# Reordering the VectorE, ScalarE and GpSimd instruction streams of two attention layers

## The chip, the cores and the metric

The kernel runs on one core of one Trainium2 chip. The metric is device time in microseconds (us). The kernel before takes 1339.58 us, the median of 3 runs (1339.39 to 1341.69).

## The reference, cut to what matters

Four graph layers are applied to x (32 graphs of 256 nodes with 256 features), all in float32, each followed by a residual addition and a layer norm: `x = layernorm(x + layer(x))`. Layers 1 and 3 are masked attention with 8 heads of 32 features:

```python
q, k, v = split_heads(h @ Wq.T + bq), split_heads(h @ Wk.T + bk), split_heads(h @ Wv.T + bv)
scores = einsum('bhqd,bhkd->bhqk', q, k) / sqrt(32)      # masked by adj == 0
attn = softmax(scores, axis=-1)
out = einsum('bhqk,bhkd->bhqd', attn, v) reshaped to (b, n, 256), then @ Wo.T + bo
```

Layer 0 is a message passing step, layer 2 a graph attention with one head. The change touches only layers 1 and 3.

## The kernel before, in words

One graph is one unit of work. Every engine has its own instruction list, written out by hand, and engines meet only at counting semaphores. For each layer `run_layers` calls `step(g)` on each engine for g = -2 to 35; a step is called a round here. In round g the engines work on graph g and also on its neighbours: `g+1` and `g+2` are being prepared, `g-1` and `g-2` are being finished. Rounds 6 to 27 are a hardware loop whose body is two rounds, so it runs 11 times and comes back to its head 10 times per layer; the other rounds are unrolled. Nothing plans the order: what stands first in a step is issued first, and an instruction that waits holds everything behind it on its engine.

A product in float32 is made from a high and a low part: ScalarE copies the high part of a transposed tile out of PSUM, VectorE (or GpSimd) subtracts it to get the low part, and TensorE multiplies three pairs (`three_pass`, line 243).

TensorE in attention round g (from line 817): q of g+1 (needs `xt_high` and `xt_low` of g+1), transpose of head 0's probabilities (line 762), the second half of the weighted sum of g-1 (line 779), transpose of head 1, transpose of the repeated reciprocals of g-1 (line 798), scores of g's heads 4 to 7 (line 742), transpose of head 2, k of g+1, head 3, v of g+1, head 4, first half of the weighted sum of g, head 5, transpose of x of g+2 (line 411), scores of g+1's heads 0 to 3 (line 742), head 6, output projection of g-1, head 7. The scores of heads 0 to 3 and of heads 4 to 7 share four banks, so each half waits for the maxima of the other half.

VectorE takes, per head, the masked maximum (line 977), then copies the transposed probabilities of the even heads out of PSUM (line 987); ScalarE does the exponentials (line 897, each with a sum) and copies the odd heads (line 907). VectorE also adds the residual (`y_sum`, line 1023), makes layer norm statistics (`dve_stats`, lines 442 and 450), copies k (line 964), makes the low part of x (`dve_xt_low`, line 424), takes the reciprocals of the softmax sums (`recip_sums`, line 992) and scales the attention output (`normalize_o`, line 998). ScalarE copies q and v (lines 878, 885), the transposed reciprocals (line 913), the high part of o (line 919) and of x (line 419). GpSimd spreads the reciprocals over the features (`recip_rows`, line 672), adds the bias to the residual (line 503), does the end of the layer norm (lines 457, 461, 469) and the low part of o (line 680). SyncE issues, per round, the load of graph g+3 (it waits for the residual of g+1, whose buffer it takes) and then the store of g-2. `y_sum` of a graph waits for the layer norm output of the graph in front of it.

The waits that the prediction follows are these:

```python
pe.wait_ge(S["xt_low"], g.count(1, 1))                    # q of g
dve.wait_ge(S["scores_ps"], g.count(2, h // HG + 1))      # masked_max(g, h)
dve.wait_ge(S["pt_ps"], g.count(H, h + 1))                # pt_even(g, h)
pe.wait_ge(S["recip_rep_ready"], g.count(1, 1))           # transpose_recip(g)
act.wait_ge(S["o_ready"], g.count(1, 1))                  # o_high(g): after normalize_o(g)
wait(dve, S["out_ready"], g.count())                      # y_sum(g)
```

Of the kernel before, what the change touches and what calls it, by code (L numbers as in the profile page):

```python
# [21 lines left out]
B, N, D = 32, 256, 256  # L22
# [82 lines left out]
def graph_layers_kernel(nc, x, adj, L0_W, L0_b, L1_Wq, L1_bq, L1_Wk, L1_bk, L1_Wv, L1_bv, L1_Wo, L1_bo,  # L105
# [3 lines left out]
    with ctx:  # L109
# [508 lines left out]
        class Attention(Layer):  # L618
# [44 lines left out]
            def gpsimd(self, pool):  # L663
                S = self.s

                def recip_rows(g):
                    pool.wait_ge(S["recip_ready"], g.count(1, 1))
                    wait(pool, S["recip_t_ps"], g.count())
                    part(pool)
                    r = recip[:].rearrange("p (h q) -> p h q", q=NT)  # L670
                    for qt in range(NT):
                        last = nc.gpsimd.tensor_scalar(recip_rep[:, qt].rearrange("p (h d) -> p h d", h=H),  # L672
                                                       r[:, :, qt:qt + 1].to_broadcast([P, H, DH]),
                                                       defined[:, qt:qt + 1], 1.0, ALU.mult, ALU.mult)
                    last.then_inc(S["recip_rep_ready"], 1)

                def o_low(g):
                    pool.wait_ge(S["o_high"], g.count(1, 1))
                    part(pool)
                    nc.gpsimd.tensor_tensor(o_parts[LOW][:].rearrange("p t n -> p (t n)"),  # L680
                                            o_t[:].rearrange("p t n -> p (t n)"),
                                            o_parts[HIGH][:].bitcast(F32).rearrange("p t n -> p (t n)"),
                                            ALU.subtract).then_inc(S["o_low"], 1)

                def step(g):
                    if g.has(-1):
                        recip_rows(g + -1)
                    if g.has(1):
                        self.pool_residual(pool, g + 1, [bias_o[self.L][:]] * NT)
                    if g.has(-2):  # L690
                        self.pool_rstd(pool, g + -2)
                    if g.has(-2) and not g.is_number(B + 1):
                        self.pool_normalize(pool, g + -2)
                    if g.has(-1) and not g.is_number(B):
                        o_low(g + -1)
                return step

            def tensor(self, pe):
# [172 lines left out]
            def scalar(self, act):  # L871
# [49 lines left out]
                def step(g):  # L921
# [9 lines left out]
                    if now:  # L931
                        exps(g, 2)
                        pt_odd(g, 1)
                    if before:
                        recip_t_copy(g + -1)
                    if now:
                        exps(g, 3)
                    if before:
                        o_high(g + -1)
                    if now:  # L940
                        exps(g, 4)
                        pt_odd(g, 3)
                        exps(g, 5)
                    if after:
                        v_copy(g + 1)
                    if now:
                        exps(g, 6)
                        pt_odd(g, 5)
                    if g.has(2):
                        self.act_xt_high(act, g + 2, S["v_ps"])  # L950
                    if now:
                        exps(g, 7)
                    if g.is_number(B - 1):
                        pt_odd(g, 7)
                return step

            def vector(self, dve):
# [31 lines left out]
                def recip_sums(g):  # L989
                    dve.wait_ge(S["exp_ready"], g.count(H, H))  # L990
                    wait(dve, S["recip_rep_ready"], g.count())
                    nc.vector.reciprocal(recip[:], sums[:, g.par, :]).then_inc(S["recip_ready"], 1)  # L992
# [33 lines left out]
                def step(g):  # L1026
# [3 lines left out]
                        masked_max(g, 1)  # L1030
                    if now:
                        masked_max(g, 2)
                        masked_max(g, 3)
                    if g.has(-2):
                        y_sum(g + -2)
                    if now:
                        pt_even(g, 0)
                    if g.has(-2):
                        self.dve_stats(dve, g + -2)
                    if g.is_number(B + 1):  # L1040
                        last_normalize(g + -2)
                    if before:
                        normalize_o(g + -1)
                    if g.is_number(B):
                        last_o_low(g + -1)
                    if now:
                        masked_max(g, 4)
                        pt_even(g, 2)
                        masked_max(g, 5)
                        masked_max(g, 6)  # L1050
                        masked_max(g, 7)
                    if after:
                        k_copy(g + 1)
                    if now:
                        pt_even(g, 4)
                    if g.has(2):
                        self.dve_xt_low(dve, g + 2)
                    if after and not g.is_number(-1):
                        masked_max(g + 1, 0)
                    if now:  # L1060
                        pt_even(g, 6)
                        recip_sums(g)
                    if after and not g.is_number(-1):
                        masked_max(g + 1, 1)
                return step


# [315 lines left out]
```

## Time and profile before

| what | value |
|---|---|
| median of the runs | 1339.58 us |
| profiled execution, device time | 1339.07 us |
| its span in the trace | 1336.8 us |
| TensorE matmul busy | 1299.2 us, 97% of the span |
| ScalarE busy | 1053.0 us, 79% |
| VectorE busy | 1041.3 us, 78% |
| GpSimd busy | 580.3 us, 43% |

The busy share is that of the whole span. The two attention layers fill about 184 to 672 us and 846 us to the end; the profile page's 40 slices show TensorE at nine tenths or more in nearly all of them and its clock at the full level. The profiled execution lasts 2.3 us longer than its span: that much lies around the span. Line numbers such as L977 are lines of the kernel before.

### The profile page before, as it was taken

Reading aid. Unit: us, or ns where it says so; the run is one execution under the profiler, and the core shown is the slowest. Engines: PE = TensorE matmul, PEld = TensorE weight load, DVE = VectorE, ACT = ScalarE, POOL = GpSimd, SP = SyncE. Lnnn points to the kernel's source line nnn. Section 1 sums busy time; section 2 is a strip of 40 time slices with the busy share of each in tenths; the row PEclk is TensorE's granted clock in tenths of the full one; section 3 lists DMA queues with packets and bytes.
Section 4 is the critical chain, followed back from the end, with each engine's and each line's share of the span. In section 5 each row is a group of like instructions: output and inputs, shape, how many; then the busy total and the mean of one; then the engine's idle time right before and its main releaser. Section 6 shows DMA issues by size and latency. Waiting matters only on the chain.

```text
span 1336.8 us, 39989 instructions
## 1 busy us (share of the span) xinstructions
PE 1299.2 (97%) x11984; PEld 1098.1 (82%) x11984; DVE 1041.3 (78%) x3847; ACT 1053.0 (79%) x3187; POOL 580.3 (43%) x906
## 2 busy tenths in 40 slices
PE   7999999999999999999899999899999999999996
PEld 6888878888888888888689888788888888888885
DVE  5788867787878787777789998587877778777875
ACT  3444458888888888888767877688888888888885
POOL 3455523454445444544423333244445444544443
PEclk9999999999999999999999999999999999999999
DMA  4233310100010101010022222101010101010000
GB/s 147 98 116 115 102 72 25 41 36 37 31 39 31 39 31 39 31 39 25 34 96 108 97 109 88 49 26 41 33 39 31 39 31 38 33 39 31 32 25 33
DMA packets 50745, 71.84 MB, mean 54 GB/s; under 512 B 6000, under 2 KB 26096, under 8 KB 50672
## 3 DMA queue, kind: packets, MB, share of 16 engines
q1 hardware_dynamic: 50672, 70.93, 14.9%
q8 instruction: 38, 0.62, 0.2%
q14 instruction: 35, 0.29, 0.1%
HBM read 12.20 MB, written 8.39 MB: 15 GB/s over the span
## 4 chain that ended last, share of the span: by engine, by line
PE 84%; DVE 7%; issue 4%; ACT 2%; DMA 1%; DVEq 1%; POOL 1%; SPq 0%; POOLq 0%; ACTq 0%
PE ps L243 38%; PE ps L762 19%; PE ps L742 10%; PE ps L779 9%; PE ps L411 3%; PE ps L798 2%; PE ps L1145 2%; DVE stats L442 1%; DVE probs L1227 1%; DVE probs_t L1284 1%; ACT probs L897 1%; DVE probs_t L1238 1%; DMA x_res<-in_L_gnn_Wo 0%; DVE mean_var L450 0%; DMA x_in<-x_res 0%
## 5 line engine op out<-in xcount | busy, mean ns | idle before, releaser
L897 ACT ACTIVATE probs<-probs,neg_max 128x256 f32<-128x256 f32 x1024 | 509.5, 502 | 32.4 <-DVE neg_max L977 32.2
L977 DVE CUSTOM_DVE_ANT_0 probs<-ps,mask 128x256 f32<-128x256 f32 x1024 | 367.9, 416 | 8.8 <-PE ps L742 8.4
L762 PE MATMUL ps<-ident,probs 128*128 128x128 f32 x2048 | 321.7, 280 | 10.3 <-ACT probs L897 6.0
L762 PEld LDWEIGHTS ps<-ident,probs 128*128 128x128 f32 x2048 | 224.6, 140 | 107.6 <-issue 61.2
L672 POOL TENSOR_SCALAR recip_rep<-recip,defined 128x256 f32<-128x256 f32 x128 | 59.5, 475 | 371.0 <-DVE recip L992 371.0
L907 ACT ACTIVATE probs_t<-ps 128x512 f32<-128x512 f32 x256 | 153.0, 598 | 78.8 <-PE ps L762 78.8
L897 ACT ACTIVATION_READ_ACCUMULATOR probs<-probs,neg_max 128x1 f32 x1024 | 197.4, 193 | 0.0
L987 DVE COPY probs_t<-ps 128x512 f32<-128x512 f32 x256 | 175.6, 686 | 8.3 <-PE ps L762 6.2
L424 DVE TENSOR_TENSOR xt_l<-ps,xt_h 128x512 fp32r<-128x512 f32 x96 | 66.1, 689 | 134.9 <-ACT xt_h L419 134.9
L457 POOL TENSOR_SCALAR var_eps<-mean_var 128x2 f32<-128x2 f32 x128 | 24.5, 191 | 309.1 <-DVE mean_var L450 309.1
L469 POOL TENSOR_SCALAR y_out<-y_sb,mean_var,rstd 128x256 f32<-128x256 f32 x124 | 150.8, 1221 | 16.2 <-POOL rstd L461 16.2
L742 PE MATMUL ps<-k_sb,q_sb 32*128 32x256 f32 x2048 | 146.7, 400 | 0.7 <-DVE probs_t L1284 0.4
L779 PE MATMUL ps<-probs_t,v_sb 128*32 128x256 f32 x2048 | 137.0, 385 | 0.0
L742 PEld LDWEIGHTS ps<-k_sb,q_sb 32*128 32x128 f32 x2048 | 92.7, 184 | 24.9 <-issue 21.0
L461 POOL TENSOR_TENSOR rstd<-var_eps,minus_half 128x2 f32<-128x2 f32 x128 | 90.9, 710 | 10.8 <-POOL var_eps L457 0.3
L998 DVE TENSOR_TENSOR o_t<-ps,recip_t 128x512 f32<-128x512 f32 x64 | 44.3, 692 | 62.5 <-ACT recip_t L913 46.5
L503 POOL TENSOR_TENSOR x_res<-x_in,bias_o 128x256 f32 (+1 forms) x128 | 91.6, 737 | 0.0
L779 PEld LDWEIGHTS ps<-probs_t,v_sb 128*32 128x32 f32 x2048 | 53.6, 109 | 43.4 <-issue 21.3
L977 DVE DVE_READ_ACCUMULATOR2_ANT neg_max<- 128x1 f32 x1024 | 85.2, 83 | 0.0
L680 POOL TENSOR_TENSOR o_t_l<-o_t,o_t_h 128x512 fp32r<-128x512 f32 x62 | 80.4, 1297 | 8.5 <-ACT o_t_h L919 8.5
L411 PE MATMUL ps<-ident,x_in 128*128 128x128 f32 x512 | 77.6, 274 | 4.2 <-DVE xt_l L424 1.5
L419 ACT ACTIVATE xt_h<-ps 128x512 fp32r<-128x512 f32 x96 | 57.0, 594 | 26.2 <-PE ps L411 25.5
(185 smaller groups left out, 3418.3 us busy)
## 6 DMA issues: line engine op xcount, KB each, us to landing
x_res<-y_out SPq DMA_DIRECT2D x96, 256.0 KB, 2.3
x_in<-x_res SPq DMA_DIRECT2D x96, 256.0 KB, 2.3
x_in<-in_x SPq DMA_DIRECT2D x32, 256.0 KB, 2.7
out_y<-y_out SPq DMA_DIRECT2D x32, 256.0 KB, 2.1
x_res<-in_L_gnn_W SPq DMA_DIRECT2D x3, 256.0 KB, 4.9
x_res<-in_L_gnn_Wq SPq DMA_DIRECT2D x2, 256.0 KB, 4.9
x_res<-in_L_gnn_Wk SPq DMA_DIRECT2D x2, 256.0 KB, 5.2
x_res<-in_L_gnn_Wv SPq DMA_DIRECT2D x2, 256.0 KB, 5.4
```

Source lines behind the costliest of these rows:

```text
L243: last = nc.tensor.matmul(pe_out, st[a], mv[b], start=(i == 0), stop=(i == n - 1))
L411: last = nc.tensor.transpose(ps[:, BANK_X, dt * N + nt * P:dt * N + (nt + 1) * P], x_in[:, g.par, nt * D + dt * P:nt * D + (dt + 1) * P], ...
L461: nc.gpsimd.tensor_tensor(rstd[:], var_eps[:], minus_half[:], ALU.pow).then_inc(self.s["rstd_ready"], 1)
L469: last = nc.gpsimd.tensor_scalar(y_out[:, g.par, nt * D:(nt + 1) * D], self.y(g)[:, nt, :], mean_var[:, nt, 0:1], rstd[:, nt:nt + 1], ALU. ...
L503: last = nc.gpsimd.tensor_tensor(self.x_of(g, slice(nt, nt + 1)), x_in[:, g.par, s], const[nt], ALU.add)
L742: last = nc.tensor.matmul(ps[:, BANK_S + a, qt * N:(qt + 1) * N], q_sb[head, g.par, ot, qt * P:(qt + 1) * P], k_sb[head, g.par, ot, :], st ...
L762: last = nc.tensor.transpose(ps[:, bank, kt * N + qt * P:kt * N + (qt + 1) * P], probs[:, h, qt, kt * P:(kt + 1) * P], ident[:])
L779: last = nc.tensor.matmul(ps[a * DH:(a + 1) * DH, BANK_O, ot * N:(ot + 1) * N], v_sb[:, g.par, kt, h * DH:(h + 1) * DH], probs_t[:, h, kt ...
L897: last = nc.scalar.activation(probs[:, h, qt, :], probs[:, h, qt, :], ACT.Exp, bias=neg_max[:, g.par, j:j + 1], scale=-1.0, accum_out=sums ...
L907: nc.scalar.activation(probs_t[:, h, :], ps[:, self.probs_bank(g, h), :], ACT.Copy).then_inc(S["pt_odd"], 1)
L977: last = nc.vector.tensor_tensor_reduce(probs[:, h, qt, :], ps[:, BANK_S + h % HG, qt * N:(qt + 1) * N], mask[:, qt, :], -SCALE, HIGHEST, ...
L987: nc.vector.tensor_copy(probs_t[:, h, :], ps[:, BANK_PT, :]).then_inc(S["pt_even"], 1)
```

## The change

On VectorE, the reciprocals of the sums of graph g, taken at the end of round g, are taken in round g+1 behind `y_sum` (for the last graph they stay where they were). The maximum of head 3 moves behind the copy of head 0, `normalize_o` moves from in front of maximum 4 to behind maximum 5, the copy of head 4 moves in front of the copy of k, and the first maximum of the next graph and the copy of head 6 move in front of the low part of x. On ScalarE, the copy of the transposed reciprocals moves behind exponential 3, the high part of o behind exponential 4 and odd copy 3, and the high part of x behind exponential 7. On GpSimd, the low part of o moves in front of the residual and the layer norm. No instruction is added or removed and no wait is changed.

```diff
 # gpsimd step
                     if g.has(-1):
                         recip_rows(g + -1)
+                    if g.has(-1) and not g.is_number(B):
+                        o_low(g + -1)
                     if g.has(1):
                         self.pool_residual(pool, g + 1, [bias_o[self.L][:]] * NT)
...
-                    if g.has(-1) and not g.is_number(B):
-                        o_low(g + -1)
 # scalar step
                         pt_odd(g, 1)
+                        exps(g, 3)
                     if before:
                         recip_t_copy(g + -1)
                     if now:
-                        exps(g, 3)
+                        exps(g, 4)
+                        pt_odd(g, 3)
                     if before:
                         o_high(g + -1)
                     if now:
-                        exps(g, 4)
-                        pt_odd(g, 3)
                         exps(g, 5)
...
                         exps(g, 6)
                         pt_odd(g, 5)
-                    if g.has(2):
-                        self.act_xt_high(act, g + 2, S["v_ps"])
-                    if now:
                         exps(g, 7)
                     if g.is_number(B - 1):
                         pt_odd(g, 7)
+                    if g.has(2):
+                        self.act_xt_high(act, g + 2, S["v_ps"])
 # vector step
                         masked_max(g, 2)
-                        masked_max(g, 3)
                     if g.has(-2):
                         y_sum(g + -2)
+                    if before and not g.is_number(B):
+                        recip_sums(g + -1)
                     if now:
                         pt_even(g, 0)
+                        masked_max(g, 3)
                     if g.has(-2):
                         self.dve_stats(dve, g + -2)
...
+                    if now:
+                        masked_max(g, 4)
+                        pt_even(g, 2)
+                        masked_max(g, 5)
                     if before:
                         normalize_o(g + -1)
                     if g.is_number(B):
                         last_o_low(g + -1)
                     if now:
-                        masked_max(g, 4)
-                        pt_even(g, 2)
-                        masked_max(g, 5)
                         masked_max(g, 6)
                         masked_max(g, 7)
+                        pt_even(g, 4)
                     if after:
                         k_copy(g + 1)
-                    if now:
-                        pt_even(g, 4)
+                    if after and not g.is_number(-1):
+                        masked_max(g + 1, 0)
+                    if now:
+                        pt_even(g, 6)
                     if g.has(2):
                         self.dve_xt_low(dve, g + 2)
                     if after and not g.is_number(-1):
-                        masked_max(g + 1, 0)
-                    if now:
-                        pt_even(g, 6)
+                        masked_max(g + 1, 1)
+                    if g.is_number(B - 1):
                         recip_sums(g)
-                    if after and not g.is_number(-1):
-                        masked_max(g + 1, 1)
```

## Rows read from the trace of the kernel before

**Rows 1.** The page: busy time of the engines; two of GpSimd's groups (busy, mean ns).

```profile
PE 1299.2 (97%) x11984; PEld 1098.1 (82%) x11984; DVE 1041.3 (78%) x3847; ACT 1053.0 (79%) x3187; POOL 580.3 (43%) x906
...
L503 POOL TENSOR_TENSOR x_res<-x_in,bias_o 128x256 f32 (+1 forms) x128 | 91.6, 737 | 0.0
L680 POOL TENSOR_TENSOR o_t_l<-o_t,o_t_h 128x512 fp32r<-128x512 f32 x62 | 80.4, 1297 | 8.5 <-ACT o_t_h L919 8.5
```

**Rows 2.** Chain of waits from 500 to 540 us: its shares by line.

```profile
by line: PE ps L243 40.4%; PE ps L762 27.8%; PE ps L742 13.5%; PE ps L779 13.3%; PE ps L798 3.3%; PE ps L411 2.2%
```

**Rows 3.** Timeline (start, length, engine, line), TensorE: first-half scores, first q load, twice.

```profile
511.89 1.15 PE L742 MATMUL ps<-k_sb,q_sb 32*128 32x256 f32 x16
...
515.35 0.19 PEld L243 LDWEIGHTS ps<-xt_h,w1q_h 128*128 128x128 f32 x1
...
526.87 1.15 PE L742 MATMUL ps<-k_sb,q_sb 32*128 32x256 f32 x16
...
530.20 0.19 PEld L243 LDWEIGHTS ps<-xt_h,w1q_h 128*128 128x128 f32 x1
```

**Rows 4.** Timeline, VectorE, end of the round that began at 500 us.

```profile
512.76 0.69 DVE L424 TENSOR_TENSOR xt_l<-ps,xt_h 128x512 fp32r<-128x512 f32 x1 [2.01 <-ACT xt_h L419]
513.37 0.42 DVE L977 CUSTOM_DVE_ANT_0 probs<-ps,mask 128x256 f32<-128x256 f32 x1
...
514.06 0.69 DVE L987 COPY probs_t<-ps 128x512 f32<-128x512 f32 x1
514.66 0.24 DVE L992 RECIPROCAL recip<-sums 128x16 f32<-128x16 f32 x1
```

**Rows 5.** Timeline: scores that VectorE waits for; a VectorE copy that TensorE waits for.

```profile
645.52 1.15 PE L742 MATMUL ps<-k_sb,q_sb 32*128 32x256 f32 x16
...
646.92 0.42 DVE L977 CUSTOM_DVE_ANT_0 probs<-ps,mask 128x256 f32<-128x256 f32 x1 [2.13 <-PE ps L742]
...
714.78 0.68 DVE L1238 TENSOR_SCALAR probs_t<-ps 128x512 f32<-128x512 f32 x1
...
715.51 1.59 PEld L1145 LDWEIGHTS ps<-v_sb,probs_t 128*128 128x128 f32 x8 [0.51 <-DVE probs_t L1238]
```

**Rows 6.** Timeline: GpSimd's round, and the load of the reciprocals' transpose.

```profile
515.19 0.93 POOL L672 TENSOR_SCALAR recip_rep<-recip,defined 128x256 f32<-128x256 f32 x2 [5.73 <-DVE recip L992]
...
518.80 0.47 PEld L798 LDWEIGHTS ps<-ident,recip_rep 128*128 128x128 f32 x4
...
519.59 0.19 POOL L457 TENSOR_SCALAR var_eps<-mean_var 128x2 f32<-128x2 f32 x1 [2.07 <-DVE mean_var L450]
...
520.87 2.43 POOL L469 TENSOR_SCALAR y_out<-y_sb,mean_var,rstd 128x256 f32<-128x256 f32 x2 [0.30 <-POOL rstd L461]
```

**Rows 7.** One line's instructions (min/median/max ns), GpSimd's layer norm output.

```profile
L469 POOL TENSOR_SCALAR y_out<-y_sb,mean_var,rstd x124: 1209/1218/1664, 222.5 to 1328.5; 128x256 f32<-128x256 f32 x124
```

**Rows 8.** Timeline, layer 1, round of the last graph.

```profile
649.88 0.63 PE L762 MATMUL ps<-ident,probs 128*128 128x128 f32 x4 [0.78 <-ACT probs_t L907]
650.38 0.69 DVE L1023 TENSOR_TENSOR y_sb<-ps,x_res 128x512 f32<-128x512 f32 x1
650.44 1.07 PE L779 MATMUL ps<-probs_t,v_sb 128*32 128x256 f32 x16
650.99 0.68 DVE L987 COPY probs_t<-ps 128x512 f32<-128x512 f32 x1
...
651.81 0.63 PE L762 MATMUL ps<-ident,probs 128*128 128x128 f32 x4 [0.30 <-ACT probs L897]
...
652.80 1.15 PE L742 MATMUL ps<-k_sb,q_sb 32*128 32x256 f32 x16
...
656.53 0.50 ACT L897 ACTIVATE probs<-probs,neg_max 128x256 f32<-128x256 f32 x1
```

**Rows 9.** Timeline, layer 1, a round later: from scaling o to its high part.

```profile
665.70 0.69 DVE L998 TENSOR_TENSOR o_t<-ps,recip_t 128x512 f32<-128x512 f32 x1
...
666.42 0.63 ACT L919 ACTIVATE o_t_h<-o_t 128x512 fp32r<-128x512 f32 x1 [1.03 <-DVE o_t L998]
```

More of the change, by code:

```diff
@@ L1046, in step @@
                     if now:
-                        masked_max(g, 4)
-                        pt_even(g, 2)
-                        masked_max(g, 5)
                         masked_max(g, 6)
                         masked_max(g, 7)
+                        pt_even(g, 4)
                     if after:
                         k_copy(g + 1)
-                    if now:
-                        pt_even(g, 4)
-                    if g.has(2):
-                        self.dve_xt_low(dve, g + 2)
                     if after and not g.is_number(-1):
@@ L1061, in step @@
                         pt_even(g, 6)
-                        recip_sums(g)
+                    if g.has(2):
+                        self.dve_xt_low(dve, g + 2)
                     if after and not g.is_number(-1):
                         masked_max(g + 1, 1)
+                    if g.is_number(B - 1):
+                        recip_sums(g)
                 return step
```

## The prediction

> **What bounds the kernel now.** I read the page first, for the shares. TensorE's matmul row is busy for 97% of the span; VectorE, ScalarE and GpSimd have 20 to 57% to spare [rows 1]. Then I read the chain of waits inside an attention layer. Over 40 us of layer 1 it holds TensorE's lines alone [rows 2]. The timeline gives the length of a round: the first-half scores of one round and the next start 526.87 - 511.89 = 14.98 us apart, the q products 530.20 - 515.35 = 14.85 us [rows 3]. Between the first pair lies the place where the hardware loop returns to its head, 10 times a layer; it costs 0.13 us just ahead of q. So a round is as long as TensorE's own list. A reordering of the other engines cannot shorten it. It can only win where TensorE does wait, in the last round or two of each attention layer, and it can lose wherever a moved instruction now reaches TensorE late. The question for each edit is therefore its slack before the TensorE instruction that waits for it, which I read from the timeline of each engine.
>
> **The edit with no slack: the low part of x.** The next round begins with q, and q waits for the low part of x. Before, VectorE makes that part first (512.76) and then does maximum 0 of the next graph (513.37) and the copy of head 6 (514.06) [rows 4]; it is done at 513.45, and q's first weight load comes at 515.35: 1.9 us of slack [rows 3, 4]. Now the same three stand as maximum 0, copy, low part. Maximum 0 cannot go ahead of its scores, so I measure everything from the start S of the first-half scores (TensorE, 511.89).
>
> - Before, q follows S by 515.35 - 511.89 = 3.46 us in a round with the loop's return, and by 530.20 - 526.87 = 3.33 us in one without [rows 3].
> - Where VectorE stands idle for scores, the maximum starts 646.92 - 645.52 = 1.40 us after S [rows 5]. Before, it starts 513.37 - 511.89 = 1.48 us after it, because the low part of x is in front of it. VectorE will be idle there now, so I take 1.40.
> - Maximum to copy 0.69 us (513.37 to 514.06); copy to the next instruction 0.60 us (514.06 to 514.66) [rows 4]. The low part starts at S + 2.69.
> - A VectorE operation of 0.68 us lets a waiting weight load go 0.73 us after its own start (714.78 to 715.51) [rows 5]; the low part lasts 0.69 us [rows 4], so I take 0.74.
> - Sum: q can go at S + 1.40 + 0.69 + 0.60 + 0.74 = S + 3.43.
>
> Against 3.33 that is 0.10 us late in a round without the return, and against 3.46 it is in time in a round with it. q of graphs 2 to 31 is reached this way, 30 per layer: 60 rounds, 20 of them with the return. 40 x 0.10 = 4.0 us. The terms are each good to about 0.03 us; I bound the sum by 0.03 us (1.2 us in all, maximum 0 at 1.33) and 0.20 us (8 us, and 1.4 us more from the return rounds at 0.07). The delay does not heal: S, VectorE's path and q lie on one ring, once per round.
>
> **The reciprocals.** Counted from S: low part at 2.69, then 0.61 to maximum 1 (512.76 to 513.37), 0.69 and 0.69 for maxima 1 and 2, 0.61 for `y_sum` (650.38 to 650.99): the reciprocals start at S + 5.29. GpSimd starts 0.53 us later (514.66 to 515.19) and needs 0.93 us: S + 6.75 [rows 4, 6, 8]. TensorE loads for the transpose 518.80 - 515.35 = 3.45 us after q [rows 3, 6], with q now at S + 3.43: S + 6.88. The landing of the semaphore must fit in 0.13 us; with VectorE's 0.05 us it does. I take zero and keep it as a rival. In the old order this slack was 518.80 - 516.12 = 2.7 us. The copy of head 0 is not held: with the whole 0.24 us of the reciprocals [rows 4] it is due at S + 5.53, when its transposes, which stand behind q's 1.4 us, have only just ended.
>
> **GpSimd and SyncE.** The low part of o now waits for the high part at the head of GpSimd's list, and the residual, the layer norm and recip of the next graph queue behind it. In the frame of rows 4, o is scaled at about 507.8 and its high part is done at about 509.2; 1.30 us for the low part, 2 x 0.74 us for the residual [rows 1], and 520.87 + 2.43 - 519.59 = 3.71 us for the layer norm [rows 6] end at 515.7. `y_sum`, which waits for it, comes at S + 4.68 = 516.6. Slack 0.9 us: nothing. SyncE's load of g+3 waits for the residual and goes out some 9 us later, at about 512, with the store behind it; it lands in under 3 us and its first reader on TensorE is more than 10 us away. Nothing. The other moves (maximum 3, copies of k and head 4, odd copies, v) I followed in the same frame; each keeps 0.1 to 1 us in front of its TensorE reader, and that reader's time is set by TensorE. The exponentials 3 to 7 still end before their transposes. Nothing.
>
> A rule of the Trainium skill bears on the moved GpSimd work. The row of the layer norm output shows 1209 ns at least, 1218 at the median and 1664 at most [rows 7], so this GpSimd operation, under which VectorE's copies out of PSUM run every round, is not held by them. The Trainium skill (SBUF — State Buffer, Who interferes with whom) says that VectorE and GpSimd share one port pair under an exclusive lock, that copies in a two-port mode take it, and that one of the two then stands still for a whole instruction. By the row the sum stays; by that rule, if the copy of head 0 took the lock, the kernel would be at the time of the fourth rival below.
>
> **The ends of the layers.** In the round of the last graph there is no q, k or v to hide anything. Taking maximum 3 (0.69) and the reciprocals (0.24 at most) from in front of `y_sum`, and putting the latter behind it, lets the copy of head 0 start as soon as its transposes end: 649.88 + 0.66 = 650.54 instead of 650.99. The weighted sum ends at 651.44 (650.44 + 1.00, since the next group starts a little over 1 us after it), so head 1 goes at about 651.45 instead of 651.81, and the scores at 652.46 instead of 652.80: a gain of 0.34 us [rows 8]. Then it is lost: maximum 4 at 652.46 + 1.40 = 653.86, copy 2 at +0.69, maximum 5 at +0.60, scaling of o at +0.69 = 655.84, and ScalarE's high part 0.72 us after that (665.70 to 666.42) [rows 9], at 656.56. It takes 0.57 us of ScalarE, and exponential 5 stands behind it: 657.13 instead of 656.53 [rows 8]. ScalarE is the bound there, so the end of the layer comes 0.60 us later. Both attention layers: 1.2 us, with bounds of -0.7 (only the gain) and +1.8. In the first round, scores 4 to 7 wait for maximum 3 behind copy 0; I estimate 0.1 us a layer from the spacings of rows 4: 0.2 us, between 0 and 0.4.
>
> **Sum.** 4.0 + 1.2 + 0.2 = 5.4 us on the profiled execution: 1339.07 (a span of 1336.8 and 2.3 around it) + 5.4 = 1344.5. The median of the runs lies 0.5 us above the profiled one, so I predict 1345.0 us. What a measurement of this kernel can tell from no change is 0.2%, 2.7 us, that is 1336.9 to 1342.3.
>
> **Rivals.**
> 1. *The repeated reciprocals become the bound* (12%). If GpSimd's result reaches TensorE 0.25 us after its end, the path is S + 7.00 against 6.88, and 6.91 with the return: 0.12 x 40 + 0.09 x 20 = 6.6 us more, 1351.6. For it: only 0.13 us are left. Against it: VectorE's results land in 0.05 us.
> 2. *q is not late, and the ends win* (14%). If an idle VectorE starts a maximum 1.30 us after S or earlier, q is in time; from that point on the 4.0 us vanish. If then the high part of o is also not late, the 0.34 us of each last round stays: 1339.6 - 0.7 = 1338.9, not slower than before. For it: the records' ends are modelled and a few hundredths decide. Against it: the 1.40 of an idle VectorE is a measured start to start.
> 3. *Only the ends lose* (4%): 1339.6 + 1.4 = 1341.0, within the 0.2%.
> 4. *GpSimd is locked out by the copy of head 0* (3%). recip_rows would start about 0.45 us late, in every one of 60 rounds: 27 us, 1372. The row of the layer norm output speaks against it.
>
> **How the numbers follow.** The forecast has 67%, its own range 1342.5 to 1350; with the rivals above the range that leaves out 2 in 10 is 1341.0 to 1350.5. Slower by over 0.2%: the forecast, rivals 1 and 4, 82%, and 1% for stalls that I have missed: 83%. Within: rival 3 and most of rival 2, 14%. Faster needs a gain of 2.7 us, which no wait of TensorE that these edits touch holds: 3%.
>
> **What the profile of the changed kernel would show.** TensorE's q load at S + 3.43 in rounds without the return, with VectorE's xt_l named as what it waited for, about 0.1 us each; rounds of about 14.96 to 14.98 us throughout, with and without the return; VectorE idle ahead of maximum 0; xt_l starting at S + 2.69; recip_rep ending at S + 6.75; in the last graph's round a ScalarE wait of about 0.4 us on o_t, and exponential 5 starting 0.6 us later against the round's first-half scores. The forecast is wrong if q still starts at S + 3.33, or if a larger wait than these appears on TensorE.

## The result, and the profile after

The changed kernel takes 1354.08 us (median of 4 runs, 1353.34 to 1354.72) against 1340.00 us for the kernel before, run beside it (4 runs): a ratio of 1.0103, 95% interval 1.0085 to 1.012. It is 14.1 us slower, where 5.4 were forecast, and the time lies 3.6 us above the upper end of the range. The profiled execution takes 1354.26 us with a span of 1351.8 us, which is 15.0 us more span than before. The page, then the list of waits (engine, line, whom it waited for: us in total, times, longest):

```profile
PE 1311.2 (97%) x11984; PEld 1100.6 (81%) x11984; DVE 1051.1 (78%) x3847; ACT 1055.8 (78%) x3187; POOL 581.2 (43%) x906
...
POOL o_t_l L680 <- ACT o_t_h L919: 363.1, 62, 6.4
...
DVE probs L976 <- PE ps L742: 172.4, 126, 1.9
```

```profile
by line: PE ps L243 37.3%; PE ps L762 28.3%; PE ps L742 16.1%; PE ps L779 12.5%; PE ps L411 3.3%; PE ps L798 3.3%
...
504.36 1.60 PE ps L243 x12
...
519.39 1.66 PE ps L243 x12
```

The second fence is the chain of waits of the kernel after from 500 to 540 us, with two of its pieces. Shares say little: TensorE is "busy" for 97% as before [rows 1], and the chain still names TensorE's lines alone [rows 2]. The loss hides inside a busy row: q's two pieces of the chain last 1.60 and 1.66 us, where a k or v group of the same 12 products lasts 1.44. Before, q's pieces were 1.56 us in a round with the loop's return and 1.44 in one without:

```profile
515.49 1.56 PE ps L243 x12
...
530.47 1.44 PE ps L243 x12
```

The timeline shows why. These are TensorE's first-half scores, VectorE's three operations and q's first load in two successive rounds (line numbers have moved by one: L976 is the maximum, L986 the even copy):

```profile
500.76 1.15 PE L742 MATMUL ps<-k_sb,q_sb 32*128 32x256 f32 x16
...
502.17 0.42 DVE L976 CUSTOM_DVE_ANT_0 probs<-ps,mask 128x256 f32<-128x256 f32 x1 [1.85 <-PE ps L742]
...
502.86 0.69 DVE L986 COPY probs_t<-ps 128x512 f32<-128x512 f32 x1
503.46 0.68 DVE L424 TENSOR_TENSOR xt_l<-ps,xt_h 128x512 fp32r<-128x512 f32 x1
...
504.26 0.19 PEld L243 LDWEIGHTS ps<-xt_h,w1q_h 128*128 128x128 f32 x1
...
515.79 1.15 PE L742 MATMUL ps<-k_sb,q_sb 32*128 32x256 f32 x16
...
517.26 0.42 DVE L976 CUSTOM_DVE_ANT_0 probs<-ps,mask 128x256 f32<-128x256 f32 x1 [1.91 <-PE ps L742]
...
519.35 0.19 PEld L243 LDWEIGHTS ps<-xt_h,w1q_h 128*128 128x128 f32 x1 [0.21 <-issue]
```

The ring that the prediction describes is there: q follows the scores by 3.50 us in the round that begins at 500.76 and by 3.56 in the next, where it was 3.33 and 3.46 [rows 3]. The row of q's load names no wait for the low part of x, as the prediction had expected of it; the delay shows only in the distances. VectorE's wait for scores ahead of a maximum is its largest now. Second, the handover from layer 1 to layer 2: GpSimd, SyncE's queue, and TensorE's first transpose of layer 2.

```profile
662.89 1.28 POOL L680 TENSOR_TENSOR o_t_l<-o_t,o_t_h 128x512 fp32r<-128x512 f32 x1 [5.56 <-ACT o_t_h L919]
...
665.51 2.43 POOL L469 TENSOR_SCALAR y_out<-y_sb,mean_var,rstd 128x256 f32<-128x256 f32 x2 [0.24 <-POOL rstd L461]
...
667.96 0.49 SPq L403 DMA_DIRECT2D x_res<-y_out  x1
668.62 1.16 SPq L393 DMA_DIRECT2D x_in<-x_res  x2
...
671.07 0.63 PE L411 MATMUL ps<-ident,x_in 128*128 128x128 f32 x4 [2.79 <-DMA x_in<-x_res]
```

Before, the same stretch was:

```profile
654.19 2.42 POOL L469 TENSOR_SCALAR y_out<-y_sb,mean_var,rstd 128x256 f32<-128x256 f32 x2 [0.24 <-POOL rstd L461]
656.58 1.29 POOL L680 TENSOR_TENSOR o_t_l<-o_t,o_t_h 128x512 fp32r<-128x512 f32 x1
...
656.64 0.49 SPq L403 DMA_DIRECT2D x_res<-y_out  x1
657.29 1.16 SPq L393 DMA_DIRECT2D x_in<-x_res  x2
...
662.02 0.60 PE L411 MATMUL ps<-ident,x_in 128*128 128x128 f32 x4
```

GpSimd now stands idle for 5.56 us at the head of its list, with the layer norm of graph 29 queued behind the low part of o; the store of graph 29 waits for that norm, and the loads that open layer 2 stand behind this store in SyncE's list. TensorE waits 2.79 us for them; before, its first transpose of layer 2 came at 662.02 without a wait.

To divide the 15.0 us of span, I take from each trace the starts of TensorE's load for the transposed reciprocals (L798), 32 per attention layer. "Body" is the first to the 30th, "end" the 30th to the 32nd:

| us | round without / with loop return | body, layers 1 + 3 | end, layer 1 | end, layer 3 |
|---|---|---|---|---|
| before | 14.86 / 14.99 | 432.08 + 432.10 | 14.29 + 11.92 | 14.28 + 10.95 |
| after | 15.02 / 15.09 | 436.34 + 436.38 | 14.20 + 15.78 | 14.50 + 11.82 |

The 15.09 of the kernel after also stands in the loop's last pass, which has no return. The bodies cost 4.26 + 4.28 = 8.5 us, the end of layer 1 3.8 us, that of layer 3 1.1 us. Of the remaining 1.6 us, 1.05 lie ahead of the first such load (205.80 to 206.85). Of these, 0.84 lie ahead of the first scores of layer 1 (184.42 to 185.26), in a stretch that the change does not touch; that start was 184.38 to 185.86 in the traces of this study and did not follow the edits. The other 0.21 are the first late q of the layer: it follows its scores by 3.49 us instead of 3.28. Layer 3 has the same 0.21 us ahead of its first such load, so the ring costs 8.54 + 0.42 = 9.0 us in all. Some 0.3 us lie in layer 2.

### The profile page after: what moved, and what is told of

The parts are those of the page before. It is cut to its first block, busy times and chain, and to the rows that moved or that the text cites. A ratio compares the mean times of both kernels' runs of the same rounds, so it can differ in the third digit from the quotient of the medians.

```text
span 1351.8 us, 39989 instructions
## 1 busy us (share of the span) xinstructions
PE 1311.2 (97%) x11984; PEld 1100.6 (81%) x11984; DVE 1051.1 (78%) x3847; ACT 1055.8 (78%) x3187; POOL 581.2 (43%) x906
## 4 chain that ended last, share of the span: by engine, by line
PE 85%; DVE 7%; issue 4%; ACT 1%; DMA 1%; POOL 1%; DVEq 1%; SPq 0%; POOLq 0%
PE ps L243 38%; PE ps L762 19%; PE ps L742 10%; PE ps L779 9%; PE ps L411 3%; PE ps L798 2%; PE ps L1147 2%; DVE stats L442 1%; DVE probs L1229 1%; DVE probs_t L1240 1%; DVE probs_t L1286 1%; DMA x_in<-x_res 1%; PE ps L235 1%; ACT probs L897 0%; DVE mean_var L450 0%
## 5 line engine op out<-in xcount | busy, mean ns | idle before, releaser
L976 DVE CUSTOM_DVE_ANT_0 probs<-ps,mask 128x256 f32<-128x256 f32 x1024 | 380.8, 419 | 172.9 <-PE ps L742 172.4
L986 DVE COPY probs_t<-ps 128x512 f32<-128x512 f32 x256 | 176.3, 689 | 24.2 <-PE ps L762 20.3
L976 DVE DVE_READ_ACCUMULATOR2_ANT neg_max<- 128x1 f32 x1024 | 85.1, 83 | 0.0
L488 ACT ACTIVATE y_out<-probs_t,shift,rstd 128x256 f32<-128x256 f32 x128 | 69.2, 588 | 8.4 <-POOL shift L480 8.4
```

The costliest lines, as they stand in the source:

```text
L976: last = nc.vector.tensor_tensor_reduce(probs[:, h, qt, :], ps[:, BANK_S + h % HG, qt * N:(qt + 1) * N], mask[:, qt, :], -SCALE, HIGHEST, ...
L986: nc.vector.tensor_copy(probs_t[:, h, :], ps[:, BANK_PT, :]).then_inc(S["pt_even"], 1)
```

## Experiments: taking the change apart

Four parts are named here. *x*: maximum 0 and the copy of head 6 ahead of the low part of x, and the high part behind exponential 7. *early*: the reciprocals behind `y_sum`, maximum 3 behind the copy of head 0. *late o*: the scaling of o behind maximum 5, ScalarE's two operations later, the copy of head 4 ahead of k's. *GpSimd*: the low part of o at the head of its list. Each ratio is to the kernel before, run beside the variant on the same chip.

**The x part alone (x_only)**, on the kernel before:

```diff
-                    if g.has(2):
-                        self.dve_xt_low(dve, g + 2)
                     if after and not g.is_number(-1):
                         masked_max(g + 1, 0)
                     if now:
                         pt_even(g, 6)
+                    if g.has(2):
+                        self.dve_xt_low(dve, g + 2)
+                    if now:
                         recip_sums(g)
# and on ScalarE: act_xt_high(g + 2) behind exps(g, 7)
```

> The kernel before with one part of the change: the high part of x behind exponential 7 on ScalarE, the low part of x behind maximum 0 of the next graph and the copy of head 6 on VectorE. Ring theory (scores, maximum 0, copy 6, low part of x, q): q comes S + 3.50 us after the start S of the first-half scores in unrolled rounds and half of the loop's, S + 3.56 in the others, against 3.33 and 3.46 before; 40 x 0.17 + 20 x 0.10 = 8.8 us slower than before, 1348.5 to 1349. Rival (the rounds are long because of the reciprocals or of GpSimd's new order, and q only seems to wait): 0 to 1 us slower. By the price in my forecast: 4.0 us.

Measured: 1363.03 us, ratio 1.0174 (1.016 to 1.0188): +23.0 us, some 14 us more than expected. Its rounds last 15.26 and 15.33 us, longer than those of the whole change. VectorE from one maximum 0 on, and the loads of TensorE behind it:

```profile
506.09 0.42 DVE L976 CUSTOM_DVE_ANT_0 probs<-ps,mask 128x256 f32<-128x256 f32 x1 [2.54 <-PE ps L742]
...
507.39 0.68 DVE L424 TENSOR_TENSOR xt_l<-ps,xt_h 128x512 fp32r<-128x512 f32 x1
507.99 0.24 DVE L991 RECIPROCAL recip<-sums 128x16 f32<-128x16 f32 x1
...
510.15 0.69 DVE L1022 TENSOR_TENSOR y_sb<-ps,x_res 128x512 f32<-128x512 f32 x1
510.76 0.68 DVE L986 COPY probs_t<-ps 128x512 f32<-128x512 f32 x1
```

```profile
510.25 0.59 PEld L779 LDWEIGHTS ps<-probs_t,v_sb 128*32 128x32 f32 x16 [0.17 <-issue]
511.49 0.42 PEld L762 LDWEIGHTS ps<-ident,probs 128*128 128x128 f32 x4 [0.65 <-DVE probs_t L986]
```

Between maximum 0 and the copy of head 0 now stand the copy of head 6, the low part of x, the reciprocals, maxima 1, 2 and 3 and `y_sum`, with no idle time for VectorE between them. TensorE's load stands still for 0.65 us for that copy; 0.41 of this is there in the kernel before too and costs nothing, as the weighted sum's products cover it. The other 0.24 us and the 0.17 of a late q make the 0.40 us by which a round is longer. This is a second ring, one that the first-half scores start as well. In the full change its *early* part takes maximum 3 (0.69 us) out of it, which hides it there.

**The whole change without the x part (after_x_back).** The edit is the reverse of the one above, on the changed kernel.

> The changed kernel with only the x parts put back where they were. Ring theory: the rounds return to 14.85 and 14.99 us and 8.8 to 9.1 us of the 14 come back; what is left, about 5 us, lies outside the repeated rounds (last rounds of the two attention layers, 0.7 and 1.0 us, and the handover from layer 1 to layer 2, 3 us), so 1344 to 1345. Rival (the reciprocals stand close behind q): the rounds stay at about 15 us and less than 4 us come back.

Measured: 1346.00 us, ratio 1.0043 (1.003 to 1.0057), rounds of 14.86 and 14.99: the rounds are those of before, 8.1 us come back. The ring through the low part of x is the whole cost of the repeated rounds. The end of layer 1 stays (14.18 + 15.78).

**The early part alone (early_only)** and **early + x (early_x)**:

```diff
                         masked_max(g, 2)
-                        masked_max(g, 3)
                     if g.has(-2):
                         y_sum(g + -2)
+                    if before and not g.is_number(B):
+                        recip_sums(g + -1)
                     if now:
                         pt_even(g, 0)
+                        masked_max(g, 3)
...
                         pt_even(g, 6)
-                        recip_sums(g)
                     if after and not g.is_number(-1):
                         masked_max(g + 1, 1)
+                    if g.is_number(B - 1):
+                        recip_sums(g)
```

> The kernel before with only the reciprocals taken behind y_sum of the next round and maximum 3 behind the copy of head 0. Theory: in repeated rounds nothing, TensorE never waits for these (14.86 and 14.99 us stay); in each attention layer's last round the copy of head 0 starts 0.45 us earlier and 0.3 us is gained, 0.1 us is lost in the first round: 0.2 to 0.6 us faster in all, not to be told from no change. Rival (the reciprocals reach TensorE late once they are taken behind y_sum): rounds longer by 0.1 us or more, 6 us slower.

> The kernel before with the two moves of early_only and the two x parts moved. x_only came out at +23 us, with rounds of 15.26 and 15.33 us: a second ring, which has maximum 3 and the reciprocals in front of the copy of head 0 (due S + 6.87 us at head 1's transposes against 6.57 for a q at S + 3.50). Two-ring theory: with maximum 3 behind that copy the second ring is slack and the rounds fall back to the first ring's 15.02 and 15.09 us: 8.6 to 9 us slower than before. Rival (the 23 us of x_only are one ring, or contention): the rounds stay at 15.26.

Measured: early_only 1339.67 us, ratio 0.9994 (0.9985 to 1.0003), with the end rounds at 13.95 and 13.95 instead of 14.29 and 14.28, and rounds of 14.86 and 14.99. early_x 1348.43 us, ratio 1.0054 (1.0041 to 1.0068), rounds of 15.03 and 15.10. So x costs 23.0 us on the kernel before and 8.8 us on the early part. The two-ring account holds: the edits don't add up, because each ring has slack of its own and the longer one decides.

**q waiting by name for one part only (after_one_wait).** The low part of x cannot exist before the high part, so the first of q's two waits is implied by the second.

```diff
                 def q(g):
-                    pe.wait_ge(S["xt_high"], g.count(1, 1))
                     pe.wait_ge(S["xt_low"], g.count(1, 1))
```

> The changed kernel; TensorE's q waits for the low part of x alone, which itself waits for the high part, and no longer for both by name. Theory that two waits in front of a weight load cost the 0.06 us by which q's load follows the start of the low part at 0.80 where 0.74 was taken: rounds of 14.96 and 15.03 us, 60 x 0.06 = 3.6 us less, 1350.5 us. Rival, that 0.80 is the write's own end and the pass of the semaphore: rounds stay 15.02 and 15.09, 1354 us (within 0.6).

Measured: 1351.90 us, ratio 1.0086 (1.0072 to 1.01), beside 1354.08 for the change. q's load follows the start of the low part by 0.73 to 0.74 us, where it was 0.79 to 0.80 in the change; only the first such round of each layer stays at 0.80:

```profile
498.98 1.15 PE L741 MATMUL ps<-k_sb,q_sb 32*128 32x256 f32 x16
...
501.68 0.68 DVE L424 TENSOR_TENSOR xt_l<-ps,xt_h 128x512 fp32r<-128x512 f32 x1
...
502.41 0.19 PEld L243 LDWEIGHTS ps<-xt_h,w1q_h 128*128 128x128 f32 x1
```

That is S + 3.43, the number of the prediction; in the second round of the loop's body it is S + 3.50 or 3.51. The bodies are 1.58 and 1.46 us shorter (434.76, 434.92), 3.04 in sum; the medians differ by 2.2, and this kernel's runs spread from 1350.5 to 1354.2. In the profiled one layer 2 took 4 us longer, with a granted clock of 0.96 in the 48 us behind the handover against 1.00 in the trace of after.

The edit gives 0.06 us a round back, but the number of waits alone does not explain them. In x_only the load at 511.49 waits for two semaphores (`exp_ready`, met over 1 us before, and then `pt_even`) and follows the copy at 510.76 by 0.73 us; the load of [rows 5] waits for three, of which the late one stands first, and follows by 0.73 as well. Why q's two waits cost 0.06 us is open.

## Experiments: the handover

**GpSimd's order alone (pool_only)** on the kernel before, and **the change with GpSimd's order put back (after_pool_back)**:

```diff
                     if g.has(-1):
                         recip_rows(g + -1)
+                    if g.has(-1) and not g.is_number(B):
+                        o_low(g + -1)
                     if g.has(1):
                         self.pool_residual(pool, g + 1, [bias_o[self.L][:]] * NT)
...
-                    if g.has(-1) and not g.is_number(B):
-                        o_low(g + -1)
```

> The kernel before with only the low part of o moved ahead of the residual and the layer norm on GpSimd. Handover theory (the load of layer 2's first graph stands behind the store of graph 29 in SyncE's list, that store waits for GpSimd's layer norm of graph 29, which now waits for the high part of o): the layer norm ends at about 660.1 instead of 656.6, the load lands at about 663.1, its transpose goes about 1.1 us late; 1 to 1.5 us slower in all, all of it at the handover. Rival (GpSimd's order costs in every round): several us, rounds longer than 14.86.

> The changed kernel with GpSimd's order of before. Handover theory: the 3.0 us wait of TensorE for the load of layer 2's first graph goes, and the last round of layer 3 loses up to 0.3 us less; the rounds stay at 15.02 and 15.09: 3.0 to 3.3 us faster than the changed kernel, about 1351. Rival (the transposes there wait for something else, such as SyncE's own issue or the ends of ScalarE's work): within 0.5 us of the changed kernel.

Measured: pool_only 1343.40 us, ratio 1.0026 (1.0017 to 1.0035), all of it in one place: its last step of layer 1 takes 15.85 instead of 11.92 us, its rounds and its other ends are as before. The traces show 3.9 us there, the medians 3.3 in all. after_pool_back 1350.38 us, ratio 1.0079 (1.0065 to 1.0093), 3.7 us under the change, with 14.05 + 12.83 at the end of layer 1 (was 14.20 + 15.78) and 14.04 + 11.85 in layer 3 (was 14.50 + 11.82). So the part that I had set at nothing costs 3.3 us alone and 3.7 within the change.

**The loads of layer 2 ahead of the store of graph 29 (after_load_first)**, with GpSimd's order left as changed:

```diff
-TRANSFERS_OPENED_AFTER = {**OPENED_AFTER, (2, B): [], (2, B + 1): [-1]}
+TRANSFERS_OPENED_AFTER = {**OPENED_AFTER, (1, B - 1): [], (1, B - 2): [-2], (2, B): [], (2, B + 1): [-1]}
```

> The changed kernel, except that SyncE issues the loads of layer 2's first two graphs one round earlier, ahead of the store of graph 29. Handover theory: the 2.8 us that TensorE waits for the load go, with GpSimd's new order kept: 2.8 to 3.2 us faster than the changed kernel (1351 us), rounds unchanged at 15.02 and 15.09. Rival (GpSimd's later layer norm holds the handover in another way, for instance through y_sum of graph 30 or the reciprocals of graph 31): under 1 us faster.

Measured: 1351.28 us, ratio 1.0072 (1.0058 to 1.0086). SyncE's queue:

```profile
655.39 0.49 SPq L403 DMA_DIRECT2D x_res<-y_out  x1
656.04 1.16 SPq L393 DMA_DIRECT2D x_in<-x_res  x2
668.13 0.50 SPq L403 DMA_DIRECT2D x_res<-y_out  x1
```

The loads go 12 us ahead of the store that held them, and the last step of layer 1 falls from 15.78 to 12.81 us, although the layer norm is as late as in the change (y_out at 665.68). It is the position behind the store, and not the late norm itself, that costs 3.0 us.

The 0.46 us that GpSimd's order costs in layer 3 (14.50 against 14.04) is the same kind of thing on another engine. VectorE in the round of the last graph of layer 3, kernel after:

```profile
1325.96 0.69 DVE L1022 TENSOR_TENSOR y_sb<-ps,x_res 128x512 f32<-128x512 f32 x1 [0.56 <-POOL y_out L469]
1326.57 0.24 DVE L991 RECIPROCAL recip<-sums 128x16 f32<-128x16 f32 x1
1326.73 0.63 DVE L986 COPY probs_t<-ps 128x512 f32<-128x512 f32 x1
```

`y_sum` of one graph waits for the layer norm of the graph in front of it, and the reciprocals and the copy of head 0 stand behind `y_sum`. In a repeated round there were 0.8 us to spare (y_out ends at 519.72, `y_sum` starts at 520.53). In front of the last graph's round no further x is transposed (the scores come earlier) or split (VectorE has no low part to make), and there the slack is gone. Layer 1 has the same wait, 0.26 us at 655.32, and its step is 0.15 us longer (14.20 against 14.05).

## Experiments: the late o, and a faster kernel

**Early + late o (early_o_late)**, the x part and GpSimd as before, and, by oversight of mine, the copy of head 4 still behind k's:

```diff
+                    if now:
+                        masked_max(g, 4)
+                        pt_even(g, 2)
+                        masked_max(g, 5)
                     if before:
                         normalize_o(g + -1)
...
-                        masked_max(g, 4)
-                        pt_even(g, 2)
-                        masked_max(g, 5)
                         masked_max(g, 6)
                         masked_max(g, 7)
                     if after:
                         k_copy(g + 1)
                     if now:
                         pt_even(g, 4)
# and on ScalarE: exps(g, 3) ahead of recip_t_copy, exps(g, 4) and pt_odd(g, 3) ahead of o_high
```

> early_only with the scaling of o behind maximum 5, the transposed reciprocals behind exponential 3 and the high part of o behind exponential 4. Theory: rounds unchanged; in the last round of each attention layer ScalarE waits for o and exponential 5 comes 0.9 us later than in early_only, so 1.8 to 2 us slower than early_only and 1.2 to 1.6 us slower than before. Rival (the order of ScalarE does not matter, since its idle time is larger elsewhere): equal to early_only within 0.5 us.

Measured: 1373.41 us, ratio 1.0239 (1.0225 to 1.0253), rounds of 15.375 and 15.47 us. A miss by 32 us. VectorE, and TensorE's loads:

```profile
503.29 0.69 DVE L998 TENSOR_TENSOR o_t<-ps,recip_t 128x512 f32<-128x512 f32 x1
...
505.27 0.88 DVE L964 TENSOR_SCALAR k_sb<-ps,bias_k 128x256 f32<-128x256 f32 x2
506.06 0.69 DVE L987 COPY probs_t<-ps 128x512 f32<-128x512 f32 x1
...
506.80 0.42 PEld L762 LDWEIGHTS ps<-ident,probs 128*128 128x128 f32 x4 [0.95 <-DVE probs_t L987]
```

VectorE had the scaling of o done ahead of maximum 4, while it waited for scores. Now it comes in the busy stretch behind them, and everything after it is 0.6 us later; the copy of head 4 comes last, behind 0.88 us of k, and TensorE's load waits 0.95 us for it in each round, where it was 0.41 before: 0.54 us more, and a round is 0.5 us longer. The candidate causes were this and GpSimd's low part of o, at the end of its list here. One more kernel tells them apart: the changed kernel with the x part and GpSimd's order both put back **(after_x_pool_back)**, which differs from early_o_late in two lines:

```diff
+                    if now:
+                        pt_even(g, 4)
                     if after:
                         k_copy(g + 1)
-                    if now:
-                        pt_even(g, 4)
```

> The changed kernel with both the x edit (maximum 0 and the copy of head 6 in front of the low part of x, the high part behind exponential 7) and GpSimd's order put back; what stays is the early half, the late scaling of o, and the copy of head 4 in front of k's. It differs from the kernel with the early half and the late o (1373.4 us, rounds 15.375 and 15.47) in the order of those two copies alone. Theory of the third ring (k's copy of 0.88 us stands in front of the copy of head 4, whose transposes it so delays): the rounds go back to 14.86 and 14.99 us, and only the last rounds cost: 14.05 + 12.83 against 14.29 + 11.92 in layer 1, 14.04 + 11.85 against 14.28 + 10.95 in layer 3, as with GpSimd's order alone put back, so +0.67 and +0.66 us: 1341.4 us (1340.8 to 1342). Rival: the long rounds come from the low part of o, which stands at the end of GpSimd's list and so follows the late high part by a layer norm: the rounds stay at 15.375 and 15.47, 1373 us.

Measured: 1341.43 us, ratio 1.001 (1.0001 to 1.0019), rounds of 14.86 and 14.995, ends of 14.04 + 12.83 and 14.03 + 11.85. Two lines are worth 32 us: with the copy of head 4 first, the late o costs nothing in a repeated round. What is left is the loss in the last rounds, 0.66 and 0.65 us.

**Fewer loop returns (early_body4).** The early part is the only one with a gain, 0.34 us a layer. Together with a loop body of four rounds:

```diff
-HEAD = 6
+HEAD = 8
...
-        with eng.Fori(0, (B - HEAD - 4) // 2) as t:
-            step(Graph(t + HEAD // 2, 0))
-            step(Graph(t + HEAD // 2, 1))
+        with eng.Fori(0, (B - HEAD - 4) // 4) as t:
+            step(Graph(t * 2 + HEAD // 2, 0))
+            step(Graph(t * 2 + HEAD // 2, 1))
+            step(Graph(t * 2 + (HEAD // 2 + 1), 0))
+            step(Graph(t * 2 + (HEAD // 2 + 1), 1))
```

> The kernel with the early half alone (1339.67 us), and a hardware loop whose body holds four rounds instead of two, with eight rounds written out ahead of it instead of six: 4 returns a layer instead of 10. Theory that each return costs 0.13 us in an attention layer, whatever the size of the body: 6 x 2 x 0.13 = 1.6 us less in the two attention layers, and at most as much in the other two: 1338.1 us (1336.8 to 1338.4), under both kernels. Rival: a larger body costs more for its return or for its instructions' fetch: 1340 us or more.

Measured: 1337.76 us, ratio 0.9983 (0.9974 to 0.9992): faster than both kernels, by 2.5 us against before. A return round lasts 15.02 to 15.05 us, the others 14.83 to 14.89; there are 4 returns per layer. The bodies are 431.67 and 431.68 us, 0.6 less each than early_only's; the stretch between the two attention layers is 1.9 us shorter (201.95 against 203.85). Which round there gains is open. So is why the end of layer 1 is at 14.29 again and only layer 3 (14.04) keeps most of the early part's gain.

## Why the prediction was wrong, step by step

**The step that failed is "GpSimd and SyncE: nothing".** It weighed the moved work by its readers in a repeated round: `y_sum`, which waits for the layer norm, and SyncE's load of g+3, which waits for the residual, with the store behind it. Both were right for those rounds, since after_x_back has the rounds of before. But the same store that it followed has something else behind it at the end of layer 1, the first loads of layer 2. That is 3.0 us (15.78 against 12.81). The wait of `y_sum` in the last graph's round adds 0.15 us in layer 1 and 0.46 in layer 3: 3.6 us for a term of zero. The range had no price for GpSimd's order in its upper end: with that order put back (after_pool_back) the kernel takes 1350.38 us, which is just inside it.

**The ring through the low part of x was right in mechanism and mis-sized, 4.0 forecast and 9.0 measured** (8.5 in the bodies, 0.4 for the first late q of each layer). Its parts:
- Copy and low part of x behind the maximum: 1.30 measured, 0.69 + 0.60 = 1.29 forecast.
- Release of q: 0.80 against 0.74, which I had taken from another load [rows 5]. after_one_wait brings q to 0.73 to 0.74 and gives back 3.0 us of bodies; why q takes longer is open, as said there.
- Scores to maximum: 1.40 as forecast outside the loop and in the first round of its body, 1.47 in the second round of it, which is the one ahead of the return. The prediction had this row before it and read it wrongly: it put the 1.48 us of the kernel before [rows 3, 4] down to the low part of x standing in front. But the next round of that kernel, with the low part in front as well, has 1.40 (528.27 - 526.87):

```profile
528.27 0.42 DVE L977 CUSTOM_DVE_ANT_0 probs<-ps,mask 128x256 f32<-128x256 f32 x1
```

So the 20 rounds with a return, called in time (3.43 against 3.46), are late too. In the change q comes at S + 3.50 in a round without the return (0.17 late) and at S + 3.56 in one with it (0.10 late). In after_one_wait, where the release is as forecast, it is 0.11 and 0.05 us late, and the bodies cost 2.68 + 2.82 = 5.5 us. Of their 58 rounds, 36 x 0.11 is 4.0, 20 x 0.05 is 1.0, and 2 x 0.18 is 0.4 for the loop's last passes, which have the 1.47 and no return: 5.3 us.

The bounds that I gave for this term (8 us, and 1.4 for the return rounds) hold its sum, though a round with a return took 0.10 us and not the 0.07 of its bound. With q late in every round, rivals 2 and 3 fall.

**The reciprocals cost nothing, as forecast.** after_x_back has them late and has the rounds of before. In the change GpSimd's part runs from 506.51 for 0.93 us and ends at S + 6.68 (forecast S + 6.75). In the whole trace TensorE's load waits for them once, 0.41 us at the end of layer 3, and that step is no longer than with GpSimd's order put back (11.82 against 11.85). Rival 1 falls. What I did not see is that taking maximum 3 out of the stretch ahead of the copy of head 0 is what made room for the x part.

**The ends of the layers were right in mechanism and close in size.** The gain of 0.34 us shows in early_only (14.29 to 13.95); with the late o as well it is 0.25 (14.04). The loss: in the round of the last graph of layer 1, ScalarE's high part of o and its last odd copy follow the second-half scores so in after_x_pool_back,

```profile
652.97 1.15 PE L742 MATMUL ps<-k_sb,q_sb 32*128 32x256 f32 x16
...
657.08 0.63 ACT L919 ACTIVATE o_t_h<-o_t 128x512 fp32r<-128x512 f32 x1 [0.32 <-DVE o_t L998]
...
661.88 0.60 ACT L907 ACTIVATE probs_t<-ps 128x512 f32<-128x512 f32 x1 [0.75 <-PE ps L762]
```

and so in the kernel before, where the scores start at 652.80 [rows 8]:

```profile
654.43 0.62 ACT L919 ACTIVATE o_t_h<-o_t 128x512 fp32r<-128x512 f32 x1
...
660.80 0.60 ACT L907 ACTIVATE probs_t<-ps 128x512 f32<-128x512 f32 x1 [0.74 <-PE ps L762]
```

That is 8.91 us from the scores to the odd copy against 8.00, a loss of 0.91 where 0.94 was forecast; net 0.66 and 0.65 us a layer, where 0.60 was. ScalarE's copy still waits for TensorE at the end, which in turn waits for the exponentials: the high part of o, late itself, stands in front of exponentials 5 to 7.

**The first rounds** cost less than forecast (0.2 us). From the first scores of a layer to the same scores a round later it is 14.64 us before and 14.65 in the change in layer 1, and 14.63 and 14.68 in layer 3.

Together: 9.0 for the ring, 3.6 for GpSimd's order, 1.3 for the late o and 0.1 for the first rounds is 13.9 of the 15.0 us of span; 0.84 lie at the start and some 0.3 in layer 2, for neither of which an edit was found.

**Rival 4, GpSimd locked out by the copy of head 0, falls.** In the change the two run together in the repeated rounds, and the 128 instructions of `recip_rows` are as long as ever:

```profile
506.44 0.69 DVE L986 COPY probs_t<-ps 128x512 f32<-128x512 f32 x1 [0.16 <-PE ps L762]
506.51 0.93 POOL L672 TENSOR_SCALAR recip_rep<-recip,defined 128x256 f32<-128x256 f32 x2 [1.74 <-DVE recip L991]
...
L672 POOL TENSOR_SCALAR recip_rep<-recip,defined x128: 474/477/484, 205.1 to 1339.1; 128x256 f32<-128x256 f32 x128
```

The last line gives minimum, median and maximum in ns; before it was 472/475/482: none is held even 10 ns longer. The rule of the Trainium skill that the prediction weighed (SBUF — State Buffer, Who interferes with whom) would have this copy, had it taken the lock, stop the other engine for an instruction; no run here shows that for a copy out of PSUM.

## What to carry to other kernels

When an instruction is made late, follow its readers to the last round and over the boundary of the layer, in every queue: what is harmless in 60 repeated rounds can hold the first load of the next layer, and a short last round has not the slack of a full one. Measure each moved edit by the ring that it lies on, from the TensorE instruction that starts it to the one that waits; two edits on neighbouring rings are not additive, so test them alone and together. Put what TensorE reads next (the copy of head 4) ahead of what it reads later (k), and put filler work where the engine would wait, not behind that wait.

## What the runs showed of the hardware

- In front of q's weight load a second wait that had already been met costs 0.06 us: 0.79 to 0.80 us after the start of VectorE's operation with two waits, 0.73 to 0.74 with one. It is not a price of every second wait: the transposes of head 1 in x_only and of head 5 in early_o_late wait for two semaphores as well and follow the copy by 0.73 and 0.74 us.
- The return of the hardware loop costs 0.13 to 0.17 us in an attention round (14.99 against 14.86 with a body of two rounds, about 15.03 against 14.86 with one of four).
- In every second round of the hardware loop VectorE's first maximum starts 1.47 instead of 1.40 us after its scores. That is not the return: in early_body4 it is so ten times a layer, with only four returns. Here q follows the scores by 3.33 us, so no return lies between, and the maximum by 1.48. What makes it is open.

```profile
512.04 1.15 PE L744 MATMUL ps<-k_sb,q_sb 32*128 32x256 f32 x16
...
513.52 0.42 DVE L979 CUSTOM_DVE_ANT_0 probs<-ps,mask 128x256 f32<-128x256 f32 x1
...
515.37 0.19 PEld L245 LDWEIGHTS ps<-xt_h,w1q_h 128*128 128x128 f32 x1
```

- In the handover of the changed kernel, from the store's issue (667.96) through the loads behind it (668.62) to the product that reads them (671.07) it is 3.1 us; SyncE's next issue comes at 679.21.
